# A two-layer graph network: projecting only the table half in the first phase, and the self-connection tile by tile in layer 0

## What was changed

The first phase projects only the table half (160 columns) and has no clock-keeping matmul; its TensorE loop is unrolled. The transposed normalised rows of all tiles stay in SBUF (`hTs0`, `hTv0`). X is neither updated nor stored and reloaded: each quad of layer 0 loads one tile of x, copies that tile's 91 transposed rows to a small buffer, projects the self-connection on TensorE beside the third block's weights and adds it on VectorE. The load of `z1`, the first gather indices and the zeroing of the tail of layer 1's sums move to other places or engines; the row numbers of a quad's four stores are read ahead of the stores, in both layers.

```diff
 def project(t, s, r):
-    o = projected(r).rearrange("p (h f) -> p h f", h=2)
-    nc.tensor.matmul(o[:, :, 0:S0], hT[0:S0, s, 0, :], ra[n]..., start=True, stop=True)
-    nc.tensor.matmul(o[:, :, S0:F], hT[0:3 * V1, s, 1, :], rb[n]..., start=True, stop=True).then_inc(o_ps, 1)
+    o = projected(r)
+    h_s, h_v = hT_tile(t)
+    nc.tensor.matmul(o[:, 0:S0], h_s, ra[n][:, 0:S0], start=True, stop=True)
+    nc.tensor.matmul(o[:, S0:F], h_v, rb[n][:, 0:3 * V1], start=True, stop=True).then_inc(o_ps, 1)
...
-            keep_clock(1)
             project(t, s, r)
-    rolled(pe, NBATCH // 2, batches)
+    for i in range(NBATCH // 2):
+        batches(i)
...
 # first phase, SyncE
-            sp.dma_start(xs[rows, :].rearrange("(t p) f -> p t f", p=P), x_batch(q)).then_inc(xs_out, 16)
+    sp.dma_start(z1[:, :], z_flat[0:NTILE * TR].rearrange("(t p) -> p t", p=TR)).then_inc(z1_in, 16)
...
 # main phase, ScalarE, before the layers
-act.dma_start(z1[:, :], z_flat[0:TAIL0]...).then_inc(z1_in, 16)
-act.dma_start(X1[:, :]..., xs[0:TAIL0, :]...).then_inc(x1_in, 16)
-for h in range(2):
-    act.dma_start(acc[1][h, TAIL0:ROWS, :]..., zero[0:rest, :]...).then_inc(sums_zero1, 16)
...
 # main phase, SyncE: row numbers of the stores
-    for j in range(QUAD):
-        store_sums(i - 1, j)
+    starts = [first_row(i - 1, j) for j in range(QUAD)]
+    for j in range(QUAD):
+        store_sums(i - 1, j, starts[j])
...
 # layer 0, TensorE, in radial_weights(i, j)
+    if n == 0 and j == 2:
+        pe.wait_ge(k_hT, i + 1)
+        skip_matmuls(j % 2)
+def skip_matmuls(b):
+    o = skip_ps(b)
+    nc.tensor.matmul(o[:, 0:S0], k_hTs[:, :], ra[0][:, S0:2 * S0], start=True, stop=True)
+    return nc.tensor.matmul(o[:, S0:F], k_hTv[:, :], rb[0][:, 3 * V1:], start=True, stop=True)
...
 # layer 0, ScalarE, in quad(i)
+    if n == 0 and j == 0 and within(i + 1, 0, NTILE):
+        load_x1(i + 1)
-    if n == 0 and j == 3 and within(i - LAG - 1, 0, NTILE):
-        zero_next(i - LAG - 1)
+    if n == 0 and j == 3:
+        zero_next(i)
+    if n == 0 and j == 3 and within(i + 1, 0, NTILE):
+        waits_alone(act, e.w_ps, g, 1)
+        copy_hT(i + 1)
+def copy_hT(t):
+    act.activation(k_hTs[:, :], hTs0[:, tile_rows(t)], ACT.Copy)
+    act.activation(k_hTv[:, :], hTv0[:, tile_rows(t)], ACT.Copy).then_inc(k_hT, 1)
...
 # layer 0, VectorE, in multiply(i, j)
+    if n == 0 and j == 2:
+        add_skip(i, j % 2)
+def add_skip(t, b):
+    waits_alone(dve, x1_in, 16 * (t + 1), 16)
+    x_t = x1_tile(t)
+    dve.scalar_tensor_tensor(out=x_t, in0=skip_ps(b), scalar=z1[:, bass.ds(t, 1)], in1=x_t, op0=ALU.mult, op1=ALU.add).then_inc(with_skip, 1)
```

More of the change, by code:

```diff
@@ L146, in gnn_kernel @@
         z_sb = sb("z_sb", [P, NT])
+        z1 = sb("z1", [TR, NTILE])
         ident = sb("ident", [P, P])
@@ L172, in gnn_kernel @@
         hn = sb("hn", [P, 2, F])
-        hT = sb("hT", [P, 2, 2, P])
+        hTs0 = sb("hTs0", [S0, NPAD])
+        hTv0 = sb("hTv0", [3 * V1, NPAD])
         rows2 = sb("rows2", [P, 2, BATCH, F])
@@ L214, in gnn_kernel @@
         x_loaded = sem("x_loaded")
-        xs_out = sem("xs_out")
         zf_out = sem("zf_out")
+        z1_in = sem("z1_in")
+        first_idx = sem("first_idx")
         def keep_clock(count):
@@ L229, in gnn_kernel, with load_scalar_weights, load_vector_weights @@
         NODE_LOADS, OUTPUT_LOADS = 8, 7
-        def load_node_weights(eng, n, w_in):
-            a0, b0, a1, b1, _, _ = node_and_output_weights(n)
+        def load_scalar_weights(eng, n, w_in):
+            a0, b0 = node_and_output_weights(n)[0:2]
             eng.dma_start(ra[n][:, 0:S0], a0).then_inc(w_in, 16)
             eng.dma_start(ra[n][:, S0:2 * S0], b0).then_inc(w_in, 16)
+        def load_vector_weights(eng, n, w_in):
+            a1, b1 = node_and_output_weights(n)[2:4]
             for c in range(3):
@@ L238, in load_node_weights @@
                 eng.dma_start(rb[n][rows, c * V1:(c + 1) * V1], a1).then_inc(w_in, 16)
-                skip = slice((3 + c) * V1, (4 + c) * V1) if n == 0 else slice(3 * V1 + c, 6 * V1, 3)
-                eng.dma_start(rb[n][rows, skip], b1).then_inc(w_in, 16)
+                eng.dma_start(rb[n][rows, 3 * V1 + c:6 * V1:3], b1).then_inc(w_in, 16)
         def load_output_weights(eng, n, u_in):
@@ L332, in sync_setup, with scalar_setup @@
                 def sync_setup(sp):
-                    sp.wait_ge(zeroed, 1)
-                    load_node_weights(sp, 0, w_in[0])
+                    load_scalar_weights(sp, 0, w_in[0])
+                def scalar_setup(act):
+                    act.wait_ge(zeroed, 1)
+                    load_vector_weights(act, 0, w_in[0])
                 def sync_next(sp):
@@ L342, in sync_next @@
                     sp.wait_ge(zeroed, 7)
-                    load_node_weights(sp, 1, w_in[1])
+                    load_scalar_weights(sp, 1, w_in[1])
+                    load_vector_weights(sp, 1, w_in[1])
                     load_output_weights(sp, 1, u_in[1])
@@ L465, in vector_end @@
                     dve.wait_ge(chk, 2)
+                    dve.wait_ge(big_in, 80)
+                    for j in range(QUAD):
+                        dve.tensor_copy(idx[:, j, :], src_sb[:, j * CHUNKS:(j + 1) * CHUNKS]).then_inc(first_idx, 1)
                     dve.tensor_scalar(flag[:, :], worst1[:, :], 0.0, None, ALU.is_le)
@@ L470, in first_phase @@
                                "vector_early": radial_weight_parts, "vector_late": vector_late,
-                               "sync": sync_setup, "sync_next": sync_next, "sync_end": sync_end, "gpsimd_end": gpsimd_end})
+                               "scalar": scalar_setup, "sync": sync_setup, "sync_next": sync_next, "sync_end": sync_end, "gpsimd_end": gpsimd_end})
         def node_phase(X, beside):
@@ L478, in x_tile, with hT_tile @@
                 return X[:, bass.ds(t * F, F)]
-            def x_batch(q):
-                return X[:, bass.ds(q * BATCH * F, BATCH * F)].rearrange("p (t f) -> p t f", f=F)
+            def hT_tile(t):
+                return hTs0[:, bass.ds(t * P, P)], hTv0[:, bass.ds(t * P, P)]
             loaded = [sem(f"loaded{n}{b}") for b in range(2)]
@@ L504, in projected @@
                 bank = hps[:, :] if r == 4 else wps[r // 2][:, 2 * (r % 2):2 * (r % 2) + 2, :].rearrange("p a c -> p (a c)")
-                return bank[:, 0:2 * F]
+                return bank[:, 0:F]
             def steps(i):
@@ L535, in batches @@
                             sp.dma_start(table[n][rows, :].rearrange("(t p) f -> p t f", p=P), rows2[:, b, :, :]).then_inc(rows_out[b], 16)
-                            sp.dma_start(xs[rows, :].rearrange("(t p) f -> p t f", p=P), x_batch(q)).then_inc(xs_out, 16)
-                    rolled(sp, NBATCH // 2, batches, tail=2)
+                    batches(0)
+                    sp.wait_ge(zf_out, 16)
+                    sp.dma_start(z1[:, :], z_flat[0:NTILE * TR].rearrange("(t p) -> p t", p=TR)).then_inc(z1_in, 16)
+                    with sp.Fori(1, NBATCH // 2) as i:
+                        batches(i)
                     for b in range(2):
                         sp.wait_ge(rows_out[b], 8 * NBATCH)
-                    sp.wait_ge(xs_out, 16 * NBATCH)
-                    sp.wait_ge(zf_out, 16)
+                    sp.wait_ge(z1_in, 16)
                     beside["sync_end"](sp)
@@ L623, in _ @@
                     statistics(0, 1, range(BATCH))
-                    dve.wait_ge(z_in, 16)
                     def batches(i):
@@ L655, in project @@
                         wait_for(pe, row_done, t - BATCH + 1)
-                        o = projected(r).rearrange("p (h f) -> p h f", h=2)
-                        nc.tensor.matmul(o[:, :, 0:S0], hT[0:S0, s, 0, :], ra[n][:, :].rearrange("p (h f) -> p h f", h=2), start=True, stop=True)
-                        nc.tensor.matmul(o[:, :, S0:F], hT[0:3 * V1, s, 1, :], rb[n][:, :].rearrange("p (h f) -> p h f", h=2), start=True, stop=True).then_inc(o_ps, 1)
+                        o = projected(r)
+                        h_s, h_v = hT_tile(t)
+                        nc.tensor.matmul(o[:, 0:S0], h_s, ra[n][:, 0:S0], start=True, stop=True)
+                        nc.tensor.matmul(o[:, S0:F], h_v, rb[n][:, 0:3 * V1], start=True, stop=True).then_inc(o_ps, 1)
                     beside["tensor"](pe)
@@ L685, in transposed @@
                     def transposed(t, s):
[L686 to L689, removed]
+                        waits_alone(act, t_ps, t + 1, 1)
+                        h_s, h_v = hT_tile(t)
+                        act.activation(h_s, aps[s][0:S0, 0:P], ACT.Copy)
+                        act.activation(h_v, aps[s][0:3 * V1, P:2 * P], ACT.Copy).then_inc(hT_done, 1)
                     def table_row(i, b, r, t):
-                        act.wait_ge(skip_done, t + 1)
                         if r == 0:
-                            wait_for(act, rows_out[b], 16 * i)
-                        o = projected(r)[:, 0:F]
```

(82 more changed lines are left out.)

18 lines of the change are left out of this document (removed).

## The program it belongs to

```python
h = jnp.maximum(_layernorm(x), 0.0)
# layer 0, z one number per node
s0, s1 = _fctp_scalar_attr(x0, x1, z, W_sc0, W_sc1)      # self-connection
h0, h1 = _fctp_scalar_attr(x0, x1, z, W_l1_0, W_l1_1)    # table that edges gather from
w = silu(edge_features @ W_fc1 / sqrt(12)) @ W_fc2 / sqrt(100)
e0, e1 = h0[edge_src], h1[edge_src]
...
ns = segment_sum(mid_s, edge_dst) * inv
o0, o1 = _fctp_scalar_attr(ns, nv, z, W_l2_0, W_l2_1)
out0 = c_s * s0 + c_x * o0
out1 = c_s * s1 + c_x * o1
...
x = x + out
# layer 1: the same shape, its weights are edge_query @ tp_weight
```

## Baseline

| | us |
|---|---|
| median of three runs | 2402.67 |
| profiled execution | 2391.7 |
| its span | 2390.1 |
| TensorE (PE) busy | 2080.9 (87%) |
| VectorE (DVE) busy | 1522.1 (64%) |
| ScalarE (ACT) busy | 1263.0 (53%) |
| GpSimd (POOL) busy | 1659.0 (69%) |

### Its profile

The page is one execution under the profiler, slowest core; times in us unless marked ns, Lnnn a source line. Parts: engine busy times, 40 slices in busy tenths (PEclk is TensorE's granted clock), DMA queues, the critical chain, the costliest instruction groups (busy, mean ns, idle before and its releaser), DMA issues.

```text
span 2390.1 us, 76057 instructions
## 1 busy us (share of the span) xinstructions
PE 2080.9 (87%) x20252; PEld 1492.0 (62%) x20252; DVE 1522.1 (64%) x5133; ACT 1263.0 (53%) x6585; POOL 1659.0 (69%) x1719
## 2 busy tenths in 40 slices
PE   6956888888888888888886999999999999999997
PEld 5745666666666666666664666666666666666665
DVE  4324776677777777777674666666666666666664
ACT  3414455555555555555552555555555555555554
POOL 3124777777777777777772777777777777777773
PEclk9988999999999999999996999999999999999998
DMA  7463444444444444444442344444444444444442
GB/s 175 160 155 87 116 121 124 113 121 124 123 124 124 124 120 121 122 121 121 117 120 60 97 109 104 106 103 106 108 108 107 108 107 105 104 104 106 108 106 71
DMA packets 268830, 272.26 MB, mean 114 GB/s; under 512 B 88529, under 2 KB 230986, under 8 KB 268656
## 3 DMA queue, kind: packets, MB, share of 16 engines
q0 software_dynamic: 82976, 147.77, 25.4%
q1 hardware_dynamic: 159268, 111.55, 16.5%
q10 hardware_dynamic: 26539, 12.40, 2.0%
HBM read 219.47 MB, written 52.05 MB: 114 GB/s over the span
## 4 chain that ended last, share of the span: by engine, by line
PE 80%; issue 10%; ACTq 1%; DMA 1%; ACT 0%; DVE 0%; SPq 0%; POOL 0%; POOLq 0%; DVEq 0%
PE aps L804 28%; PE wps L784 15%; PE wps L782 11%; PE tps L824 8%; PE tps L1094 6%; PE hps L777 3%; PE tps L825 2%; PE tps L1096 2%; PE aps L1120 1%; PE tps L1098 1%; ACTq L1374 1%; PE aps L1119 1%; DMA split_d<-rad_p 0%; PE aps L1110 0%; DMA accin<-acc 0%
## 5 line engine op out<-in xcount | busy, mean ns | idle before, releaser
L1017 POOL DMA_INDIRECT G<-table,idx x1662 | 1622.0, 976 | 594.2 <-issue 457.0
L804 PE MATMUL aps<-Pr,S 128*32 128x160 f32 (+1 forms) x13296 | 712.3, 337 | 133.1 <-issue 125.5
L804 PEld LDWEIGHTS aps<-Pr,S 128*32 128x32 f32 x13296 | 445.5, 110 | 319.1 <-issue 256.7
L791 DVE TENSOR_TENSOR Pr<-wps,G 128x288 f32<-128x288 f32 x1385 | 550.1, 446 | 0.0
L793 DVE TENSOR_TENSOR Pr<-wps,G 128x384 f32<-128x384 f32 x554 | 306.2, 553 | 374.0 <-PE wps L784 237.4
L784 PE MATMUL wps<-tp_sb,query 64*128 64x224 f32 x1662 | 391.3, 369 | 0.0
L1233 ACT ACTIVATE agg_sb<-aps 128x64 f32<-128x64 f32 x554 | 121.9, 220 | 430.9 <-PE aps L804 427.1
L1401 DVE TENSOR_TENSOR S<-eq,meta_sb 128x384 f32<-128x384 f32 x554 | 307.4, 555 | 41.9 <-PE aps L804 31.8
L784 PEld LDWEIGHTS wps<-tp_sb,query 64*128 64x128 f32 x1662 | 291.5, 188 | 62.4 <-issue 46.2
L809 ACT ACTIVATE agg_sb<-aps 32x32 f32<-32x32 f32 x1662 | 312.9, 188 | 19.4
L782 PE MATMUL wps<-fc_sb,hid 100*128 100x192 f32 x1662 | 319.6, 328 | 0.0
(11 more groups left out here) (138 smaller groups left out, 1790.8 us busy)
## 6 DMA issues: line engine op xcount, KB each, us to landing
query<-query_t SPq DMA_DIRECT2D x139, 192.0 KB
G<-table,idx POOLq DMA_INDIRECT x1662
rad<-split_d SPq DMA_DIRECT2D x417, 54.0 KB
accin<-acc SPq DMA_DIRECT2D x138, 113.8 KB
acc<-sums SPq DMA_DIRECT2D x554, 20.0 KB
acc<-zero POOLq DMA_DIRECT2D x20, 400.0 KB, 3.6
acc<-zero ACTq DMA_DIRECT2D x69, 113.8 KB
split_d<-rad_p SPq DMA_DIRECT2D x70, 108.0 KB
```

Of the source, the lines that this page charges most:

```text
L791: return dve.tensor_tensor(out_p[:, :, col:col + 3 * V1].rearrange("p c (d v) -> p c d v", d=3), w[:, :, w_col:w_col + V1].unsqueeze(2).br ...
L804: return nc.tensor.matmul(out_ap, s_ap, p_ap[:, cols], start=start, stop=stop, tile_position=tile)
L1017: pool.indirect_dma_start(out=G[:, j, c, :], out_offset=None, in_=table[n][:, :], in_offset=bass.IndirectOffsetOnAxis(ap=idx[:, j, c:c + 1 ...
```

## Timing with the edit

Change in run time: -4.4%.

The changed kernel takes 2299.62 us (median of four, 2295.84 to 2300.83), the kernel before 2403.91 us (median of four, 2400.47 to 2408.41). The ratio is 0.9562, 95% interval 0.9542 to 0.9583: 104 us faster. The profiled execution of the changed kernel took 2300.83 us, with a span of 2298.7 us.

What follows compares the result with a forecast made beforehand. The prediction took ScalarE's queue to bound the stretch between phases, TensorE the first phase and GpSimd's gathers layer 0. Its terms gave 2403 - 28 - 32 - 20 = 2323 us; it predicted 2325 us, range 2283 to 2365.

Steps and rivals of the forecast that it cites:

- 28 us between the phases: Before the edge work: dropping ScalarE's X1 reload and moving the zeroing to SyncE frees 31 us, less some 3 us.
- 32 us in the first phase: First phase, 50 tiles: TensorE falls from about 2.2 to 1.55 us a tile without clock-keeping matmul and two projection pieces.
- 20 us in the edge layers: Layer 1: GpSimd has slack at 1.35 us per gather, so row numbers read ahead save 0.3 us in each of 66 quads.
- The exposed load of edge features: Between the phases: the first load of edge features, until now hidden, becomes exposed and costs some 3 us, an estimate.
- in layer 0 I count nothing: Layer 0: GpSimd's gather every 1.28 us is the pace, so added work loses little and no gain is counted.
- The feared slower case: ScalarE's extra work lengthens layer 0's 66 quads by 1.2 us, first phase at low clock gains nothing: 2454 us; slower 0.04.

## Looking back

### Why the prediction was right

The forecast was 2325 us with a range of 2283 to 2365, and 2299.62 was measured. It counted three gains: 28 us between the phases, 32 us in the first phase and 20 us in the edge layers. The profile shows 31, 21.5 and 39. That the sum came so near is in part luck, for the second term was 10.5 us too large and the third 19 us too small.

**The main cause, the earlier start of the edge work, was seen rightly.** Of the 91 us between the two profiled spans, 52.5 us lie ahead of the first matmul of the edge work, which moved from 196.9 to 144.4 us. The larger part, 31 us, was ScalarE, held up at its own DMA queue between the phases: it had to issue the reload of the node features and two zeroing stores before it could split the first edge features. With these issues put back in front of the changed kernel, ScalarE stood 27.50 us in the zeroing issues, the first edge matmul came 27.8 us later, and the kernel took 2327.24 instead of 2299.62 us. In that run the first phase was still without its store of X and the edge stages kept their length (1042.8 and 1111.3 us, against 1043.7 and 1110.6), so neither emptier queues nor lighter traffic in the layers explains the gap. The forecast said that the zeroing was slow only because it stood behind the reload. That was half right: in the one execution with the zeroing alone put back, the first edge matmul still came 10.4 us later, and the reload added 17.4. It also said that the zeroing moves to SyncE; on the path that this input takes it falls away. The exposed load of edge features, for which it took off 3 us, did appear, as a wait of 2.88 us.

The Trainium skill, page "DMA: Bandwidth & Descriptors", section "Issuing engines are not separate DMA queues", says that starting DMAs from several engines saves only the sequencer's time to initiate them, usually small beside the DMA itself. This case shows where that time is not small: an issue behind the 4 MB load of X on the same queue held its engine for 18.28 us, and the next for 9.18 us, as the chain of waits of the run with the old opening shows:

```profile
132.08 18.28 ACTq L1425
150.39 9.18 ACTq L1425
```

**The first phase: right mechanism, two sizes off that partly cancel.** The forecast took TensorE as the pace, which held: with the clock-keeping matmul alone put back a tile took 2.14 us instead of 1.71, and the kernel 2312.45 us. But it counted seven records of TensorE for a tile and supposed that two of four projection pieces fall away. There are eight (in these traces a float32 matmul leaves two records, a transpose one), and the pieces do not fall away, they get narrower: a tile went from 2.51 to 1.71 us, not from 2.2 to 1.55. Of the 0.80 us, 0.43 are the clock-keeping matmul, as the run shows; 0.37 are the narrower projection, whose rows take 1.15 us from start to start instead of 1.52, but this part was not undone alone. Tiles that are 0.80 us shorter should have brought some 40 us (50 x 0.80); the end of the phase moved by 21.5. The rest was swallowed by a wait: ScalarE cannot reuse its row buffer until the first table store has landed. Timeline of the kernel before:

```profile
54.87 0.39 ACT L696 ACTIVATE rows<-wps,z_sb 128x160 f32<-128x160 f32 x1 [6.16 <-DMA table<-rows]
```

and after:

```profile
63.53 0.39 ACT L696 ACTIVATE rows<-wps,z_sb 128x160 f32<-128x160 f32 x1 [13.77 <-DMA table<-rows]
```

The wait now ends 8.7 us later, so the shorter tiles ahead of it bring nothing, and 8.7 us of what the later ones bring is lost. With the loads of the vector weights moved back from ScalarE's queue to SyncE's the work began 2.7 us earlier and the phase ended no earlier (126.1 and 125.9 us). Why that store lands so late was not tried; in SyncE's queue it stands behind a store of z in pieces of four bytes, before the change too.

**The edge layers: the mechanism was named, its size was taken too low.** The forecast gave the reading ahead of the row numbers 20 us in layer 1 and nothing in layer 0. Undoing it alone in the changed kernel cost 20.4 us (2320.04 us), most of it in layer 1. Doing it alone in the kernel before brought 43.5 us (2351.31 against 2394.8 on the same chip), the largest gain that a single part showed, and made both layers as short as the whole change does (1043.7 and 1107.6 us). The chain is: four stores of sums end 1.2 to 1.5 us earlier, the load of the sums follows, VectorE no longer waits for it in every quad of four edge blocks (142.1 us of waits in layer 1 with the part undone, 39.2 with it), and TensorE gets its products in time. The gain ends where the next limit stands: twelve gathers of 1.25 us, 15.0 us a quad. From one load of sums to the next the median quad of layer 1 takes 15.35 us before, 15.34 with the part undone and 15.15 in the changed kernel; in layer 0 it is 15.30, 15.27 and 15.24.

The step that failed is "in layer 0 I count nothing". Its reason was that GpSimd, with a gather every 1.28 us, is the pace in layer 0 and has slack only in layer 1, at 1.35 us. But 1.35 came from a stretch that held part of the handover between the layers; from 1400 to 2000 us it was 1.28 there too (469 gathers in 600 us), so the two layers were alike. Layer 0 gained 16 us, and it gains 13 of them (1059.8 to 1046.7 us) even without the reading ahead, though it got more work on three engines. The forecast that GpSimd's pace would swallow the added work was right, but the kernel before did not keep that pace throughout: seven of its 66 quads of layer 0 took 16.96 us or more, at a granted clock of 0.90 or less, together 14 us above the median; in the changed kernel one quad (16.45 us) was at such a clock and long. Timeline of the kernel before in one of the seven:

```profile
338.38 1.81 PE L804 MATMUL aps<-Pr,S 128*32 128x160 f32 x24 [1.30 <-issue]
340.12 2.19 PE L824 MATMUL tps<-r,T 96*128 96x160 f32 x8
```

The same instructions take 1.02 and 1.35 us in other quads. Windows of the kernel before (the third number from the right is the granted clock):

```profile
325.00:341.00 16.00, 14.04 (x146) 10.40 (x145) 11.76 (x43) 8.40 (x39) 12.18 (x12) 0.92 0.44 117
```

and of the kernel before with the row numbers read ahead:

```profile
325.00:341.00 16.00, 14.19 (x153) 10.59 (x153) 12.03 (x45) 8.80 (x42) 12.35 (x13) 1.00 0.46 122
```

TensorE dropped to its lower level of 1.2 GHz (granted clock 0.50 from 339 to 341 us) after it had stood idle, waiting for VectorE. Both the reading ahead, which shortens that wait, and the added projection, which fills it, go with fewer such drops: nine of 66 quads of layer 0 have a granted clock below 0.95 before, one with the reading ahead alone, two with the rest of the change but without it, and two in the changed kernel. This would explain why the two gains do not add (43.5 us alone, 20.4 us on top of the rest). No run put the projection or other work into that hole alone, so for the projection this is argued and not shown.

The feared slower case did not come: without the clock-keeping matmul the granted clock of the first phase stayed 1.00, and layer 0 got no longer with ScalarE's extra copies.

Undone one at a time in the changed kernel, the opening of ScalarE, the reading ahead and the missing clock-keeping matmul account for 27.6, 20.4 and 12.8 us of the 104. The other 43 us were not taken apart by runs: they hold the narrower projection, the steadier clock of layer 0, and the 12 us by which the median of the kernel before lies above its profiled execution.

### What to carry to other kernels

Before the start of a phase, look at what an engine must issue ahead of its first compute instruction: a large load or store on its queue can hold the engine itself, here for 27.50 us, though nobody needs the data yet. A register read that stands between waits in a store sequence lies on the path of whatever loads the result back; read such numbers ahead. And when a second limit stands 2% below the first (here the gathers at 15.0 us a quad), two good parts of a change need not add up: layer 0 took 1059.8 us before, 1043.7 with the reading ahead alone, 1046.7 with everything else and 1043.7 with both.

### What was not expected of the hardware

- A DMA issue held its engine the longer the more stood ahead of it on the queue: single zeroing issues took 18.28 and 9.18 us behind a load of 4 MB, and both together 6.38 us without that load.
- A wait of 1.30 us in which TensorE stood idle was followed by matmuls at the lower clock (1.81 us for 1.02), while waits of 1.31 and 1.54 us at the same place in quads at 728 and 713 us of the same trace were not (1.02 us). What decides it stays open. The Trainium skill, page "TensorE: Matmul & The Clock Gate", section "HAM oscillation — how this bites in real kernels", tells of a matmul kernel that loses the clock again in each turn of a loop in which TensorE waits for data; the trace of before agrees for nine of layer 0's 66 quads only.
- The kernel before varies more from one occasion to the next than the changed one seems to: 2403.91, 2394.8 and 2434.4 us on three occasions, while the changed kernel with the vector weights moved back took 2295.90 us on the chip of the slowest of these.
